# Filler matmuls, bank use and the last batch's hand-overs in an attention and FFN block

**Profile.** One profiled execution on the slowest core, in us unless ns is written; L12 is line 12 of the kernel. 1 busy time (PEld: TensorE's weight loads), 2 busy tenths in 40 slices (PEclk: granted clock), 3 DMA queues, 4 the chain that ended last, 5 costly groups with the idle time before them and its releaser, 6 DMA issues.

```text
span 287.3 us, 10649 instructions
## 1 busy us (share of the span) xinstructions
PE 273.5 (95%) x3994; PEld 191.8 (67%) x3994; DVE 245.1 (85%) x498; ACT 216.2 (75%) x454; POOL 149.7 (52%) x375
## 2 busy tenths in 40 slices
PE   7877999999999999999999999999999999999983
PEld 6554667767676857677776767686776768575442
DVE  5949699998999898998999898999989898999422
ACT  3333379888897979787897979887878979788870
POOL 3438292938466482919375573916484665431212
PEclk9999599999999999999999999999999999999999
DMA  4343124231414152322504142422405150420001
GB/s 132 97 123 106 53 65 117 67 114 42 133 31 123 42 140 61 110 87 63 153 25 139 43 128 74 122 79 74 126 21 153 29 155 27 111 71 23 22 19 37
DMA packets 27394, 23.94 MB, mean 83 GB/s; under 512 B 4674, under 2 KB 24146, under 8 KB 27346
## 3 DMA queue, kind: packets, MB, share of 16 engines
q1 hardware_dynamic: 27282, 23.09, 28.4%
q10 hardware_dynamic: 64, 0.20, 0.2%
HBM read 15.47 MB, written 7.34 MB: 79 GB/s over the span
## 4 chain that ended last, share of the span: by engine, by line
PE 85%; DMA 3%; DVE 3%; issue 2%; SPq 2%; ACT 2%; POOL 1%; ACTq 1%; POOLq 0%
PE work L1048 19%; PE work L1123 18%; PE max_bank L1029 15%; PE exp_bank L1034 7%; PE work L1155 5%; PE work L1096 4%; PE work L1087 3%; PE work L1164 3%; PE work L1080 3%; DMA q_scratch<-q_part 2%; PE work L1067 2%; PE work L1076 2%; PE max_bank L1171 2%; DMA q_rows<-q_scratch 1%; PE work L1060 1%
## 5 line engine op out<-in xcount | busy, mean ns | idle before, releaser
L776 DVE TENSOR_REDUCE neg_max<-max_bank 128x2 f32<-128x512 f32 x248 | 162.0, 676 | 14.3 <-PE max_bank L1029 11.9
L626 ACT ACTIVATE probs<-exp_bank 128x512 f32<-128x512 f32 x256 | 146.9, 597 | 29.3 <-PE exp_bank L1034 27.1
L1034 PE MATMUL exp_bank<-q_rows,k_rows 51*128 51x256 bf16 x512 | 90.8, 271 | 0.9 <-ACT probs L626 0.9
L1029 PE MATMUL max_bank<-k_rows,q_rows 48*128 48x256 f16 x496 | 88.4, 272 | 0.4
L1048 PE MATMUL work<-probs,v_ext 128*32 128x256 f32 x1024 | 62.7, 382 | 0.2 <-DVE turned L784 0.2
L1123 PE MATMUL work<-r_hi,w 64*128 64x256 f16 x512 | 60.0, 270 | 0.2
L1123 PE MATMUL work<-r_lo,w 64*128 64x256 f16 x512 | 59.7, 268 | 0.0
L1029 PEld LDWEIGHTS max_bank<-k_rows,q_rows 48*128 48x128 bf16 x496 | 38.8, 94 | 24.6 <-DVE neg_max L776 7.8
L1048 PEld LDWEIGHTS work<-probs,v_ext 128*32 128x32 f32 x1024 | 29.8, 109 | 23.6 <-issue 7.4
L803 DVE SCALAR_TENSOR_TENSOR r_lo<-work,r_hi 128x512 f16<-128x512 f32 x64 | 42.1, 683 | 2.4 <-ACT r_hi L672 2.3
L672 ACT ACTIVATE r_hi<-work 128x512 f16<-128x512 f32 x64 | 36.9, 604 | 8.5 <-issue 3.8
(11 more groups left out here) (110 smaller groups left out, 429.2 us busy)
## 6 DMA issues: line engine op xcount, KB each, us to landing
k_rows<-k_scratch SPq DMA_DIRECT2D x32, 192.0 KB
q_rows<-q_scratch SPq DMA_DIRECT2D x62, 96.0 KB
q_scratch<-q_part SPq DMA_DIRECT2D x16, 192.0 KB, 2.9
xin<-x SPq DMA_DIRECT2D x16, 128.0 KB, 2.6
k_scratch<-k_part SPq DMA_DIRECT2D x16, 128.0 KB, 1.8
out<-outs SPq DMA_DIRECT2D x16, 128.0 KB, 2.4
q_rows<-max_rows SPq DMA_DIRECT2D x64, 6.0 KB
w_sb<-w SPq DMA_DIRECT2D x1, 256.0 KB, 2.7
```

Source lines behind the costliest of these rows:

```text
L626: nc.scalar.activation(probs[h // HALF][:, h % HALF, :, :].rearrange("p k q -> p (k q)"), exp_bank[h % 2][:, :], ACT.Exp, scale=EXP_SCALE) ...
L776: nc.vector.tensor_reduce(out=neg_max[:, h // HALF, h % HALF // 2, h % 2, :], in_=maxima_bank(b, h)[:, :].rearrange("p (q k) -> p q k", q=TT),
L1029: last = mm(maxima_bank(b, h)[:, t * SEQ:(t + 1) * SEQ], q[:, t * P:(t + 1) * P], k, start=True, stop=True)
L1034: last = mm(exp_bank[h % 2][:, t * SEQ:(t + 1) * SEQ], k[:, t * P:(t + 1) * P], q, start=True, stop=True)
```

**Old kernel.**

| what | value |
|---|---|
| median of 3 runs | 288.11 us (286.16 to 289.26) |
| profiled execution: its time | 289.32 us |
| profiled execution: its span | 287.3 us |
| TensorE (PE) busy | 273.5 us, 95% |
| VectorE (DVE) busy | 245.1 us, 85% |
| ScalarE (ACT) busy | 216.2 us, 75% |
| GpSimd (POOL) busy | 149.7 us, 52% |
| chain of waits, share of PE | 85% |

**Task.**

```python
xn = _layernorm(x, axis=-1)
# attention
q, k, v = (split_heads(_tlin(xn, w, s, b)) for w, s, b in qkv)
scores = jnp.einsum('bhqd,bhkd->bhqk', q, k) / jnp.sqrt(jnp.float32(HEAD))
attn = jax.nn.softmax(scores, axis=-1)
ctx = jnp.einsum('bhqk,bhkd->bhqd', attn, v).transpose(0, 2, 1, 3).reshape(B, S, H)
a = _tlin(ctx, w_o, s_o, b_o)
# FFN
h = jnp.concatenate([xn, -xn], axis=-1)
h = jax.nn.relu(s0 * _conn_dense(k0, h)) * 2
h = jax.nn.relu(s1 * _conn_dense(k1, h)) * 2
x = x + a + s2 * _conn_dense(k2, h)
```

**Modification.** All places of the order tables are new. Besides that, in the first batch the maxima use three banks in place of four, the first layer of the FFN stands far ahead, the first loads of Q rows are dealt one to ScalarE's queue and three to SyncE's, and filler transposes into the free bank stand ahead of three pieces of work. In the last batch the last eight exponentials use the two banks of the maxima as well, the second half's maxima rows are stored by two queues, and the reciprocal and the normalisation are done by halves.

```diff
-PE_AT = {"l1_0": -5, "l0_1": -78, "o": 597, "l0_0": -86, "xT": -195, "ctx0_0": 250, "qk_0": -186, "l1_1": 0,
+PE_AT = {"l1_0": -3, "l0_1": -80, "o": 599, "l0_0": -86, "xT": -197, "ctx0_0": 250, "qk_0": -189, "l1_1": 4,
...
-            ("o", 1): 1, ("o", 2): -1, ("o", 13): -9, ("o", 14): -3, ("o", 15): -9, ("l0_0", 0): -150,
+            ("o", 13): -58, ("o", 14): 99, ("o", 15): 37, ("l0_0", 0): -664, ("l0_0", 1): 10, ("l0_0", 2): -4,
...
 WARM = {-9: 14, 0: 4}
+WARM_AHEAD = {("xT", 1): 8, ("l0_0", 1): 6, ("v", 0): 9}
...
-def borrows_bank(b, h):
-
-    return b == 0 and h % 4 > 1
+FIRST_BANKS = (0, 1, 2) * 5 + (1,)
...
+        def exponentials_bank(b, h):
+            return (max_bank if b == BATCH - 1 and h >= HALF and h % 4 > 1 else exp_bank)[h % 2]
+
         def maxima_bank(b, h):
-            return (exp_bank if borrows_bank(b, h) else max_bank)[h % 2]
+            return (*max_bank, exp_bank[0])[FIRST_BANKS[h]] if b == 0 else max_bank[h % 2]
...
-            load_q(sp, 0, (1,))
+            load_q_part(sp, 0, 0, 1)
+            load_q_part(sp, 0, 1, 0)
+            load_q_part(sp, 0, 1, 1)
...
-                        store_max(b, 1)
+                        store_max(sp, b, 1, (0,) if b == BATCH - 1 else (0, 1))
...
-                pool.wait_ge(rden_ready, b + 1)
-                pool.wait_ge(ctx_turned, 2 * b + 2)
                 at_least(pool, ctxT_ready, b)
                 for half in range(2):
+                    if b < BATCH - 1:
+                        pool.wait_ge(rden_ready, b + 1)
+                        pool.wait_ge(ctx_turned, 2 * b + 2)
+                    else:
+                        pool.wait_ge(rden_ready, b + half + 1)
+                        pool.wait_ge(ctx_turned, 2 * b + half + 1)
...
-            load_q(act, 0, (0,))
+            load_q_part(act, 0, 0, 0)
...
                         copy_maxima(b, 1)
+                        if b == BATCH - 1:
+                            store_max(act, b, 1, (1,))
...
                         turn_context(b, 0)
+                        if b == BATCH - 1:
+                            denominators(b, slice(0, 1))
...
-                        denominators(b)
+                        denominators(b, slice(int(b == BATCH - 1), 2))
...
-                if b == 0 and h == 3:
-                    pe.wait_ge(bo_all_ready, 1)
-                at_least(pe, max_ready, HEADS * b + h - (3 if b == 0 else 1))
+                at_least(pe, max_ready, HEADS * b + h - (2 if b == 0 and h < HEADS - 1 else 1))
...
-                if b == 0 and h < 2:
-                    pe.wait_ge(max_ready, HEADS - 1 + h)
-                at_least(pe, probs_ready, HEADS * b + h - 1)
+                if b == 0 and h == 0:
+                    pe.wait_ge(max_ready, HEADS - 1)
+                if b == 0 and h == 1:
+                    pe.wait_ge(bo_all_ready, 1)
+                ahead = 3 if b == BATCH - 1 and h >= HALF + 2 else 1
+                if b == BATCH - 1 and h == HALF + 2:
+                    pe.wait_ge(max_ready, HEADS * BATCH)
+                at_least(pe, probs_ready, HEADS * b + h - ahead)
...
-                        last = mm(exp_bank[h % 2][:, t * SEQ:(t + 1) * SEQ], k[:, t * P:(t + 1) * P], q, start=True, stop=True)
+                        last = mm(exponentials_bank(b, h)[:, t * SEQ:(t + 1) * SEQ], k[:, t * P:(t + 1) * P], q, start=True, stop=True)
...
-                keep_warm(WARM.get(s, 0))
+                if s <= 0:
+                    keep_warm(WARM.get(s, 0))
                 scores(s)
                 for job, b in due(PE_AT, PE_LATER, s):
+                    if (job, b) in WARM_AHEAD:
+                        pe.wait_ge(bo_all_ready, 1)
+                        keep_warm(WARM_AHEAD[(job, b)], exp_bank[1])
```

More of the change, by code:

```diff
@@ L44 @@
 EXP_LAG = 17
-PE_AT = {"l1_0": -5, "l0_1": -78, "o": 597, "l0_0": -86, "xT": -195, "ctx0_0": 250, "qk_0": -186, "l1_1": 0,
[L46 to L57, removed]
[18 rows of a table removed]
-ACT_LATER = {("r0a", 0): 1, ("r0a", 1): -13, ("r0a", 2): 6, ("r0a", 13): 10, ("r0a", 14): 2, ("r0a", 15): 4,
[10 rows of a table removed]
@@ L87 @@
[L87 to L93, removed]
[3 rows of a table removed]
-             ("rden", 13): 64, ("rden", 14): 24, ("rden", 15): 16, ("turned1", 0): 6, ("turned1", 1): -9,
-             ("turned1", 2): -4, ("turned1", 13): 64, ("turned1", 14): 11, ("turned1", 15): -19}
@@ L99 @@
[L99 to L113, removed]
@@ L114 @@
-SP_LATER = {("k_store", 0): 76, ("k_store", 1): 67, ("k_store", 2): -1, ("k_store", 13): 46, ("k_store", 14): 53,
-            ("k_store", 15): 54, ("q_store", 1): 44, ("q_store", 2): -37, ("q_store", 13): -15, ("q_store", 14): -2,
-            ("q_store", 15): -8, ("out", 0): 19, ("out", 1): 57, ("out", 2): 66, ("out", 13): 181, ("out", 14): 36,
-            ("out", 15): 51, ("x", 0): 46, ("x", 1): 4, ("x", 2): 81, ("x", 13): 11, ("x", 14): 75, ("x", 15): 101,
-            ("max1", 0): -11, ("max1", 1): 54, ("max1", 2): 53, ("max1", 13): 32, ("max1", 15): 225, ("rows", 0): 21,
-            ("rows", 1): 13, ("rows", 2): 13, ("rows", 13): -15, ("rows", 14): 55, ("rows", 15): -41,
-            ("max0", 0): -5, ("max0", 1): -7, ("max0", 2): -20, ("max0", 13): 48, ("max0", 14): -12,
-            ("max0", 15): 154}
+PE_AT = {"l1_0": -3, "l0_1": -80, "o": 599, "l0_0": -86, "xT": -197, "ctx0_0": 250, "qk_0": -189, "l1_1": 4,
+         "ctx0_1": 251, "l1_3": 42, "maxT1_0": 188, "maxT1_1": 197, "ctx1_0": 380, "qk_1": -174, "ctx1_1": 383,
+         "l2": 126, "l1_2": 21, "maxT0_0": 108, "maxT0_1": 110, "v": 110}
@@ new lines @@
+ACT_AT = {"r0a": -75, "max1": 194, "r0b": -72, "q": -166, "max0": 97, "k": -156, "r1b": 63, "v": 109, "ffn": 122,
+          "r1a": 59, "xT": -204}
+DVE_AT = {"back": 526, "outs": 617, "r1b": 75, "stats": -323, "r1a": 61, "r0b": -55, "meanvar": -279, "turned0": 277,
+          "r0a": -68, "rden": 398, "turned1": 386}
+POOL_AT = {"q_rest": 315, "split0": 565, "q_mid": 333, "q_lo": 375, "q_hi": 305, "ctxn": 909, "split1": 609,
+           "y": 751, "k_lo": 353, "norm": 238, "xT_lo": 387, "k_hi": 317, "xres": 335}
@@ new lines @@
+SP_AT = {"k_store": 541, "q_store": 548, "out": 1514, "x": 184, "max1": 756, "rows": 579, "max0": 754}
+PE_LATER = {("l1_0", 0): -36, ("l1_0", 1): -5, ("l1_0", 2): -5, ("l1_0", 13): -7, ("l1_0", 14): 11, ("l1_0", 15): -6,
[19 rows of a table added]
+ACT_LATER = {("r0a", 0): 5, ("r0a", 1): -51, ("r0a", 2): -1, ("r0a", 13): 1, ("r0a", 14): 3, ("r0a", 15): 1,
[10 rows of a table added]
+DVE_LATER = {("back", 0): 2, ("back", 1): 3, ("back", 2): 2, ("back", 13): -16, ("back", 14): 1, ("back", 15): -29,
+             ("outs", 0): -31, ("outs", 1): -24, ("outs", 2): -28, ("outs", 13): -65, ("outs", 14): -13,
+             ("outs", 15): -37, ("r1b", 0): -6, ("r1b", 1): 1, ("r1b", 2): 24, ("r1b", 13): 13, ("r1b", 14): 16,
+             ("r1b", 15): -5, ("stats", 0): -32, ("stats", 1): -1, ("stats", 2): -2, ("stats", 13): 1,
+             ("stats", 14): -29, ("stats", 15): -37, ("r1a", 0): 6, ("r1a", 1): -11, ("r1a", 13): 1, ("r1a", 14): -7,
+             ("r1a", 15): -3, ("r0b", 0): 25, ("r0b", 1): -10, ("r0b", 2): -3, ("r0b", 13): 4, ("r0b", 14): 12,
+             ("r0b", 15): 5, ("meanvar", 0): -4, ("meanvar", 1): 7, ("meanvar", 2): -3, ("meanvar", 13): 8,
[5 rows of a table added]
@@ new lines @@
+POOL_LATER = {("q_rest", 0): 159, ("q_rest", 1): 9, ("q_rest", 2): 36, ("q_rest", 13): -2, ("q_rest", 14): 17,
+              ("q_rest", 15): 6, ("split0", 0): 31, ("split0", 1): 8, ("split0", 13): 3, ("split0", 14): -5,
+              ("split0", 15): -58, ("q_mid", 0): 26, ("q_mid", 1): 20, ("q_mid", 2): 47, ("q_mid", 13): 47,
+              ("q_mid", 14): 12, ("q_mid", 15): 12, ("q_lo", 0): 87, ("q_lo", 1): -17, ("q_lo", 2): 13,
+              ("q_lo", 13): 6, ("q_lo", 14): -27, ("q_lo", 15): -5, ("q_hi", 0): 113, ("q_hi", 1): -27,
+              ("q_hi", 2): -18, ("q_hi", 13): 1, ("q_hi", 14): -10, ("q_hi", 15): 8, ("ctxn", 0): 13,
+              ("ctxn", 1): -3, ("ctxn", 2): -6, ("ctxn", 13): 3, ("ctxn", 14): 102, ("ctxn", 15): 4,
+              ("split1", 1): 24, ("split1", 2): 5, ("split1", 13): 11, ("split1", 14): 23, ("split1", 15): -52,
+              ("y", 0): -2, ("y", 1): -74, ("y", 2): -26, ("y", 13): -25, ("y", 14): 4, ("y", 15): -107,
+              ("k_lo", 0): -8, ("k_lo", 1): -27, ("k_lo", 2): -8, ("k_lo", 13): 17, ("k_lo", 14): 14,
+              ("k_lo", 15): 12, ("norm", 0): -26, ("norm", 1): -98, ("norm", 2): 2, ("norm", 13): 6,
+              ("norm", 14): 17, ("norm", 15): 19, ("xT_lo", 0): 2, ("xT_lo", 1): 3, ("xT_lo", 2): -15,
+              ("xT_lo", 13): 10, ("xT_lo", 14): -14, ("xT_lo", 15): -50, ("k_hi", 0): 68, ("k_hi", 1): -23,
+              ("k_hi", 2): 24, ("k_hi", 13): 30, ("k_hi", 14): -42, ("k_hi", 15): -1, ("xres", 0): 61,
+              ("xres", 1): -91, ("xres", 13): 55, ("xres", 14): -53, ("xres", 15): -59}
@@ new lines @@
+SP_LATER = {("k_store", 0): -85, ("k_store", 1): -79, ("k_store", 2): -126, ("k_store", 13): -106,
```

(42 more changed lines are left out.)

**Forecast.** TensorE was taken to have no idle time mid-run, with the losses at the kernel's two ends. The terms summed as 288.1 - 2.5 (start) - 1.3 - 0.4 (end) = 283.9 us, range 281.2 to 287.4.

**After the run.** Slower: a run takes 1.6% more time than it did.

The changed kernel is slower: 292.15 us (290.6 to 293.26, 4 runs) against 287.52 us (286.16 to 289.26, 4 runs) for the kernel before, a ratio of 1.0158 with a 95% interval of 1.0104 to 1.0211. In a second measurement the ratio was 1.0222 (1.0159 to 1.0285). The medians in microseconds are of all runs, while the ratios and their intervals leave out the executions in a slower state of the chip, so the two need not agree to the last tenth of a per cent. The profiled execution of the changed kernel took 293.26 us, the longest of its four, with a span of 291.5 us.

What follows compares the result with a forecast made beforehand.

Steps and rivals of the forecast that it cites:

- the new order tables leave TensorE's work in the middle of the run as it is: Middle of the run: TensorE has no idle time to give back and its work stays the same; nothing expected.
- the fillers bring the clock back at the start: Start, 2 us stretches at clock 0.50 after batch 0's gaps: filler transposes keep the clock up; 2.5 us counted.
- the last batch gives back 1.3 us by more banks and queues: End, after the maxima: four exponential banks and two queues give back about half of 3.2 us of waits; 1.3 us.
- 0.4 us by the halves: End, last normalisation of 0.77 us on the chain: with the first half done ahead, about 0.4 us goes.
- The way to no gain: Start: clock falls at another gap, fillers and third bank delay the maxima, eating the tail's gain; about 288.0 us.

**Why the prediction was wrong.**

The main cause of the loss is the place that the new order tables give to two output stores in SyncE's queue. They stand behind six row loads and land when VectorE is already waiting for them (1.92 and 2.11 us). VectorE, in order, holds up the maxima and so TensorE the first time (a gap of 1.79 us); the second time it empties a PSUM bank late that TensorE needs next (a gap of 2.14 us, then about 3 us at a clock of 0.50). With these two stores alone put ahead the kernel took 289.71 us instead of 293.67 us on one chip, 4.0 of the 6.9 us by which it was slower than before; and the kernel before with only these two stores put behind took 298.27 us against 288.57 us, on another chip.

- **That the new order tables leave TensorE's work in the middle of the run as it is, so that nothing is to be expected there.** This is the step that failed, and it decides the sign. The predicted cost was nothing; the place of two stores cost 4.0 us there. TensorE's work is the same and it was almost always busy, but that it is busy rests on every transfer landing in time. The new tables for SyncE's queue move `out` from 1422 to 1514 and set the row loads of batches 14 and 15 ahead of the output stores of batches 8 and 9. No sum of busy times shows this; only the order of one queue does. The Trainium skill, page "DMA: Bandwidth & Descriptors", section "Anatomy of one DMA — SWDGE (gpsimd) path", says that a semaphore wait happens on the issuing sequencer, before dispatch, and never in the DMA engines. The trace agrees: batch 8 was written at 206 us, and its store was issued at 235.09 us, when the queue had got past the waits and loads ahead of it.

- **That the fillers bring the clock back at the start, worth 2.5 us.** The mechanism held: the clock is 1.00 where it was 0.50, and with the fillers alone in the old order the third FFN layer of batch 3 starts 2.5 us earlier than in the profiled execution before (74.97 against 77.48 us). As a term of the median it was mis-sized: the kernel before with the fillers alone measured a ratio of 0.999 (0.9957 to 1.0023), about nothing. The rows that the 2.5 us were read from came from an execution with a mean clock of 0.988; 15 of 21 other executions of the same kernel had 0.994 or more, and spans lower by 1.7 to 3.5 us than 287.3 us. The warning was there: the profiled execution of the kernel before took 289.32 us, above all three timed runs (286.16 to 289.26 us). The Trainium skill, page "TensorE: Matmul & The Clock Gate", section "What's actually happening", calls the number of matmuls at the low clock run-variable at a kernel's start; the mean clocks of 0.983 to 0.998 of one kernel agree with a variation from run to run. Where the clock fell is seen in profiled executions alone: behind gaps some 25 us into the run before, and between 272 and 278 us in the kernel before with the fillers alone.

- **That the last batch gives back 1.3 us by more banks and queues and 0.4 us by the halves.** The 0.4 us measured 0.47 us (3.48 to 3.01 us from the last context to the last output). From the last reduced maximum to the first score of the second half it became 4.7 us instead of 6.05 us, so 1.3 us, too. But from the last reduced maximum to the end the two profiled executions took 18.8 us before and 18.6 us after: from the first of those scores to the end of the last context it took 7.55 instead of 6.95 us, and from the last output's write to the end 3.3 instead of 2.35 us. That last stretch took 3.1 to 3.4 us in all six traces with the changed last batch and 2.3 us in all four without it. In the six, a load of 8 KB of instructions moves in it, ahead of the last bytes of the output; in the four that load comes after the end. Whether it makes the stretch longer was not tested. With the two stores ahead, taking the three changes of the last batch back cost nothing in the time (a ratio of 1.004 against 1.0108 with them, with intervals that overlap), and 0.8 us in the traces.

- **The way to no gain** that was named, a clock that falls at another gap at the start and maxima that come late, is not seen in the profiled start of the changed kernel. It is not ruled out for others: with the two stores ahead and SyncE's old order at the start, the profiled execution had a clock of 0.64 and 0.51 from 24 to 28 us in spite of the fillers. A new gap and a fallen clock behind it did happen in the changed kernel, but some 230 us later.

With the two stores ahead, 0.84% of loss is left (0.52 to 1.16%). The clock alone does not explain it: the executions with a mean clock of 0.995 or more spanned 286.6 to 288.7 us with the stores ahead and 283.8 to 284.7 us in the kernel before, on the same chip. The traces point at the same queue: ahead of batches 2 and 3 the K and Q stores stand behind the copy of the maxima rows, and TensorE waits 1.3 us for Q rows. With SyncE's old order put back there, 0.48% was left (0.07 to 0.9%). Whether that difference is real stays open, and what makes the rest was not found.

**What to carry to other kernels.**

When a change moves places in many order lists, write down for each in-order DMA queue what stands ahead of each store and which engine waits for that store's buffer; a store that moves behind loads can stop a kernel whose busiest engine was never idle. Before a gain is read from a stretch at half clock, compare the profiled execution's time and mean clock with the timed runs: a stretch that only a minority of the executions have gives the median next to nothing.

**What the runs showed of the hardware.**

Moving two stores of 128 KB in one queue cost 3.7% (298.27 against 288.57 us), although the stores themselves take no longer to issue than before (0.44 us each, against 0.43 and 0.48 us). In the changed kernel an output store landed 3.8 us after its issue where it followed six row loads (median of two between 230 and 260 us), against a median of 2.1 us over the whole kernel. And one and the same kernel ran with mean granted clocks from 0.983 to 0.998, with spans of 287 to 284 us.
